# A new order in the first steps of a fused attention and feed-forward kernel, and x1's transposes moved ahead of the state's matmuls

### Which function is being tuned?

```python
def rms_norm(x, gamma):
    n = jnp.sqrt(jnp.sum(x * x, axis=-1, keepdims=True))
    return gamma * (x / jnp.maximum(n, 1e-12)) * x.shape[-1] ** 0.5

def attention(x, gamma, w_q, w_kv, w_out):       # 8 heads of 16
    normed = rms_norm(x, gamma)
    q, k, v = ...                                # projections, by head
    q, k = phi(q * 16 ** -0.5), phi(k)           # phi(a) = [1, a, a_i * a_j / sqrt(2)], 273 features
    kv_state = jnp.einsum('bhnd,bhne->bhde', k, v)
    k_sum = jnp.sum(k, axis=2)
    den = jnp.einsum('bhnd,bhd->bhn', q, k_sum)
    out = jnp.einsum('bhnd,bhde->bhne', q, kv_state) / jnp.maximum(den, 1e-5)[..., None]
    return out @ w_out                           # heads side by side

def ffn(x):
    h = silu((x @ w1.T) * s1) * ((x @ w2.T) * s2)    # 128 -> 512
    h = gelu((h @ h1.T) * hs1)                       # 512 -> 512
    h = gelu((h @ h2.T) * hs2)                       # 512 -> 512
    return (h @ w3.T) * s3                           # 512 -> 128

x1 = layernorm(x + attention(x, ...))
out = layernorm(x1 + ffn(x1))
```

### What was edited?

Steps 0 and 1: the check of the weights' low bits is cut in five parts instead of six, and the first of them is a maximum taken by VectorE. Its sum over partitions (a matmul) goes ahead of project_out(1), and VectorE's reduction to lo_sum goes ahead of phi_k_main(1, 0) and sum_x1(1, 0). TensorE gets matmuls whose result nobody reads (keep_busy: one of 256 columns, four of 512) around project_out(1). The first half of q_lo(1) goes ahead of norm_scale(0).

Step 2: sums_of_q(1, 0 to 2) and rest_of_q(1, 0) go ahead of transpose_x1(1), ScalarE's squares follow, Silu's table is loaded in step 1, and the square of batch 2 and its sum move behind the gate.

Steps 2 to 15: transpose_x1 moves from the middle of layer3(t, 3) to directly ahead of state(t), x1_hi behind square_sums(t, 6) on ScalarE, and x1_lo behind the last norm_scale on VectorE. In step 16 transpose_x1 stands behind layer3(t, 3), x1_hi behind the last gelu, and x1_lo ahead of norm_scale.

The diff, with unchanged stretches left out:

```diff
--- before.py
+++ after.py
@@ ...
     ("b3", FFN, 3), ("yT", TAIL, 0), ("two0", FFN, 1), ("two1", FFN, 2), ("two2", FFN, 3), ("two3", FFN, 0),
-    ("three0", FFN, 1), ("three1", FFN, 3), ("three2", FFN, 2), ("x1T", MIDDLE, 0), ("three3", FFN, 1), ("y", FFN, 3))
+    ("three0", FFN, 1), ("three1", FFN, 3), ("three2", FFN, 2), ("three3", FFN, 1), ("x1T", MIDDLE, 0), ("y", FFN, 3))
@@ ...
-        half = KT * HID // 2
-        CHECKS = ((0, o3, 0), (o3, oh1, 1), (oh1, oh1 + half, 2), (oh1 + half, oh2, 2), (oh2, oh2 + half, 3),
-                  (oh2 + half, WN, 3))
+        middle_of_rest = oh1 + 3 * N + 5 * N // 2
+        CHECKS = ((0, o3, 0), (o3, oh1, 1), (oh1, oh1 + 3 * N, 2), (oh1 + 3 * N, middle_of_rest, 3),
+                  (middle_of_rest, WN, 3))
         w_hi = sb("w_hi", [P, WN], F32R)
@@ ...
         w_hi_ready = [sem(f"w_hi_ready{part}") for part in range(4)]
-        lo_sums_ready, lo_sums_added, lo_sum_ready = (sem(n) for n in ("lo_sums_ready", "lo_sums_added", "lo_sum_ready"))
+        first_lo_ready, lo_sums_ready, lo_sums_added, lo_sum_ready = (
+            sem(n) for n in ("first_lo_ready", "lo_sums_ready", "lo_sums_added", "lo_sum_ready"))
         sq_ready, ss_ready, ssc_ready, rn_ready, xn_ready = (
@@ ...
+        def low_bits(a, b):
+            return w_raw[:, a:b].bitcast(mybir.dt.uint16).rearrange("p (n two) -> p n two", two=2)[:, :, 0]
+
         def products(eng, j):
@@ ...
                             pe.wait_ge(w_hi_ready[part], 1)
+                        sums_of_q(1, 0)
+                        sums_of_q(1, 1)
+                        rest_of_q(1, 0)
+                        sums_of_q(1, 2)
                         transpose_x1(1, 0)
-                        sums_of_q(1, 0)
                     if ffn:
 ...
                     if is_step(t, 2):
-                        sums_of_q(1, 1)
-                        rest_of_q(1, 0)
+                        sums_of_q(1, 3)
                     if ffn:
 ...
                     if is_step(t, 2):
-                        for f in (2, 3, 4):
-                            sums_of_q(1, f)
+                        sums_of_q(1, 4)
                         rest_of_q(1, 1)
@@ ...
                         layer3(t, 3, (0, 1), in_full)
-                    if middle:
+                    if front:
+                        sums_of_q(t, 4)
+                    if ffn:
+                        layer3(t, 3, (2, 3), in_full)
+                    if is_step(t, B):
                         transpose_x1(t, 1 - par)
                     if front:
-                        sums_of_q(t, 4)
-                    if ffn:
-                        layer3(t, 3, (2, 3), in_full)
-                    if front:
                         rest_of_q(t, 1)
@@ ...
                         sums_of_q(t, 6)
+                        if middle:
+                            transpose_x1(t, 1 - par)
                         state(t)
@@ ...
                 project_q(1)
+                pe.wait_ge(lo_sums_ready, len(CHECKS) - 1)
+                pe.wait_ge(first_lo_ready, 1)
+                nc.tensor.matmul(fps[0:1, 3, 0:len(CHECKS)], half_c, lo_sums[:, :], start=True, stop=True)\
+                    .then_inc(lo_sums_added, 1)
+                keep_busy(256)
                 pe.wait_ge(w_out_loaded, 16)
                 project_out(1)
-                pe.wait_ge(lo_sums_ready, len(CHECKS))
-                nc.tensor.matmul(fps[0:1, 3, 0:len(CHECKS)], half_c, lo_sums[:, :], start=True, stop=True)\
-                    .then_inc(lo_sums_added, 1)
+                for _ in range(4):
+                    keep_busy(N)
@@ ...
                 a, b, part = CHECKS[n]
-                act.wait_ge(ffn_w_loaded[part], 16 * LOADS[part])
-                if n > 0:
-                    act.wait_ge(lo_sums_ready, n)
+                for loaded in range(1, part + 1):
+                    act.wait_ge(ffn_w_loaded[loaded], 16 * LOADS[loaded])
+                if n > 1:
+                    act.wait_ge(lo_sums_ready, n - 1)
                 unused = hid[1][1][:, :, :].rearrange("p k n -> p (k n)")
-                low = w_raw[:, a:b].bitcast(mybir.dt.uint16).rearrange("p (n two) -> p n two", two=2)[:, :, 0]
-                nc.scalar.activation(unused[:, 0:b - a], low, ACT.Copy, accum_out=lo_sums[:, n:n + 1])\
+                nc.scalar.activation(unused[:, 0:b - a], low_bits(a, b), ACT.Copy, accum_out=lo_sums[:, n:n + 1])\
                     .then_inc(lo_sums_ready, 1)
@@ ...
                 if is_step(t, 2):
-                    square_sums(1, 0)
+                    square_sums(1, 2)
                     silu(t, 0)
-                    square_sums(1, 1)
-                    square_rest(1, 0)
+                    square_sums(1, 3)
                     silu(t, 1)
-                    square_sums(1, 2, 3, 4)
+                    square(2, 0)
+                    square_sums(1, 4)
                     square_rest(1, 1)
@@ ...
                     copy_kv(t, 3)
-                if is_step(t, 1):
-                    weights_low_bits(5)
                 if ffn:
@@ ...
                     gelu(t, 0, 3)
-                if front and not is_step(t, 1):
+                if is_step(t, 1):
+                    load_table(ACT.Silu)
+                if front:
                     square_sums(t, 0, 1)
 ...
                     gelu(t, 1, 0)
-                if front and not is_step(t, 1):
+                if front:
                     square_rest(t, 0)
-                    square_sums(t, 2)
                 if is_step(t, 1):
                     x1_hi(t)
+                elif front:
+                    square_sums(t, 2)
                 if ffn:
                     gelu(t, 1, 1)
-                if front and not is_step(t, B - 1):
+                if front and not is_step(t, 1) and not is_step(t, B - 1):
                     square(t + 1, 1 - par)
 ...
                     gelu(t, 1, 2)
-                if middle and not is_step(t, 1):
-                    x1_hi(t)
                 if front and not is_step(t, 1):
@@ ...
                 if is_step(t, 0):
-                    weights_low_bits(1)
                     weights_low_bits(2)
 ...
                     square_sums(t, 6)
-                if middle:
+                if middle and not is_step(t, 1):
+                    x1_hi(t)
+                if middle and not is_step(t, 1):
                     load_table(ACT.Silu)
@@ ...
             square(0, 0)
-            weights_low_bits(0)
+            weights_low_bits(1)
             act.wait_ge(consts_loaded, 16)
@@ ...
-            def q_lo(t):
+            def q_lo(t, *groups):
                 bank = bank_of(RING, "qT")
-                dve.wait_ge(q_hi_ready, 2 * t + 1)
-                nc.vector.tensor_tensor(qT[0][64:P, :], ring[0:64, bank, :], qT[0][0:64, :].bitcast(F32), ALU.subtract)\
-                    .then_inc(q_lo_ready, 1)
-                dve.wait_ge(q_hi_ready, 2 * t + 2)
-                nc.vector.tensor_tensor(qT[1][0:64, :], ring[64:P, bank, :], qT[1][64:P, :].bitcast(F32),
-                                        ALU.subtract).then_inc(ring_free[bank], 1)
+                if 0 in groups:
+                    dve.wait_ge(q_hi_ready, 2 * t + 1)
+                    nc.vector.tensor_tensor(qT[0][64:P, :], ring[0:64, bank, :], qT[0][0:64, :].bitcast(F32),
+                                            ALU.subtract).then_inc(q_lo_ready, 1)
+                if 1 in groups:
+                    dve.wait_ge(q_hi_ready, 2 * t + 2)
+                    nc.vector.tensor_tensor(qT[1][0:64, :], ring[64:P, bank, :], qT[1][64:P, :].bitcast(F32),
+                                            ALU.subtract).then_inc(ring_free[bank], 1)
@@ ...
                     gate_mult(t, 1)
+                if is_step(t, 2):
+                    sum_squares(2)
                 if front:
@@ ...
                 if front:
-                    q_lo(t)
+                    q_lo(t, 0, 1)
                 if ffn:
@@ ...
                     gelu_tile(t, 1, 2)
-                if middle:
-                    x1_lo(t)
                 if front and not is_step(t, B - 1):
 ...
                     gelu_tile(t, 1, 3)
+                if is_step(t, B):
+                    x1_lo(t)
                 if tail:
 ...
                     norm_scale(t - 3, z, zmv, zrstd, zmv_ready, zrstd_ready, o_b, out_ready)
+                if middle and not is_step(t, B):
+                    x1_lo(t)
@@ ...
                 x_lo(0)
+                a, b, part = CHECKS[0]
+                dve.wait_ge(ffn_w_loaded[part], 16 * LOADS[part])
+                nc.vector.tensor_reduce(lo_sums[:, 0:1], low_bits(a, b), AX.X, ALU.max).then_inc(first_lo_ready, 1)
                 phi_k_main(0, 0)
                 phi_k_main(0, 1)
-                q_lo(0)
+                q_lo(0, 0, 1)
                 phi_k_main(0, 2)
@@ ...
                 normalise(1)
-                phi_k_main(1, 0)
-                sum_x1(1, 0)
                 dve.wait_ge(lo_sums_added, 1)
```

(8 more changed lines are left out.)

### What does the profiler show before the change?

One profiled execution on the slowest core, in us unless ns is written; L12 is line 12 of the kernel. 1 busy time (PEld: TensorE's weight loads), 2 busy tenths in 40 slices (PEclk: granted clock), 3 DMA queues, 4 the chain that ended last, 5 costly groups with the idle time before them and its releaser, 6 DMA issues.

```text
span 565.0 us, 11465 instructions
## 1 busy us (share of the span) xinstructions
PE 540.5 (96%) x3598; PEld 408.8 (72%) x3598; DVE 456.5 (81%) x981; ACT 461.5 (82%) x958; POOL 159.5 (28%) x246
## 2 busy tenths in 40 slices
PE   6849999999999999999999999999999999999994
PEld 3536887778688787868778786877878687786772
DVE  4875869878797997878798887879888787968764
ACT  5847798888979788897979889797988979787773
POOL 4541414123151422315142231514222241400000
PEclk9878999999999999999999999999999999999998
DMA  8000000000000000000000000000000000000000
GB/s 282 10 21 1 20 2 1 21 19 20 20 19 19 0 19 19 19 19 19 19 0 19 19 19 19 19 19 0 19 18 19 19 19 19 1 19 1 20 1 37
DMA packets 7367, 12.26 MB, mean 22 GB/s; under 512 B 817, under 2 KB 1841, under 8 KB 7345
## 3 DMA queue, kind: packets, MB, share of 16 engines
q1 hardware_dynamic: 7056, 11.86, 6.3%
q10 hardware_dynamic: 288, 0.10, 0.1%
HBM read 7.77 MB, written 4.19 MB: 21 GB/s over the span
## 4 chain that ended last, share of the span: by engine, by line
PE 88%; issue 4%; ACT 3%; DVE 2%; POOL 1%; DMA 0%; POOLq 0%; DVEq 0%; ACTq 0%
PE fps L427 28%; PE fps L430 27%; PE ring L364 6%; PE ring L394 5%; PE ring L344 5%; PE ring L318 4%; PE ring L403 3%; PE ring L411 2%; PE ring L325 2%; PE fps L472 1%; PE fps L419 1%; PE ring L305 1%; PE ring L351 1%; PE ring L374 1%; DVE h L919 1%
## 5 line engine op out<-in xcount | busy, mean ns | idle before, releaser
L427 PE MATMUL fps<-hid_hi,w_hi 128*128 128x512 f32 x576 | 229.6, 399 | 0.0
L430 PE MATMUL fps<-hid_lo,w_hi 128*128 128x512 f32 x576 | 227.0, 394 | 1.3 <-DVE hid_lo L933 0.9
L700 ACT ACTIVATE hid_hi<-fps,col 128x512 fp32r<-128x512 f32 x128 | 90.4, 706 | 54.3 <-PE fps L430 54.3
L430 PEld LDWEIGHTS fps<-hid_lo,w_hi 128*128 128x128 f32 x576 | 108.3, 188 | 25.7 <-DVE hid_lo L933 2.5
L427 PEld LDWEIGHTS fps<-hid_hi,w_hi 128*128 128x128 f32 x576 | 108.3, 188 | 25.0 <-issue 3.4
L933 DVE TENSOR_TENSOR hid_lo<-fps,hid_hi 128x512 fp32r<-128x512 f32 x128 | 88.2, 690 | 31.5 <-ACT fps L702 29.9
L702 ACT ACTIVATE fps<-fps,col 128x512 f32<-128x512 f32 x128 | 86.6, 677 | 0.0
L651 ACT ACTIVATE phiT<-ring 128x512 f32<-128x512 f32 x127 | 77.2, 637 | 2.8 <-PE ring L344 1.7
L919 DVE SCALAR_TENSOR_TENSOR h<-fps,col,gate_zo 128x512 f32<-128x512 f32 x64 | 47.9, 748 | 38.4 <-ACT gate_zo L687 33.9
L253 DVE TENSOR_TENSOR phi_k<-phi_k 128x896 f32<-128x896 f32 x64 | 69.2, 1086 | 1.4 <-ACT v_one L624 1.3
L344 PE MATMUL ring<-qT,sel 128*128 128x512 f32 x128 | 53.7, 427 | 2.2 <-ACT v_one L624 2.0
(11 more groups left out here) (99 smaller groups left out, 898.5 us busy)
## 6 DMA issues: line engine op xcount, KB each, us to landing
x_b<-in_x SPq DMA_DIRECT2D x16, 256.0 KB, 2.6
out<-gate_zo SPq DMA_DIRECT2D x16, 256.0 KB, 2.0
w_raw<-in_h SPq DMA_DIRECT2D x2, 1024.0 KB, 9.1
w_raw<-in_w SPq DMA_DIRECT2D x3, 256.0 KB, 3.9
sel_raw<-in_sel SPq DMA_DIRECT2D x1, 320.0 KB, 5.0
w_qkv_raw<-in_w_kv SPq DMA_DIRECT2D x1, 128.0 KB, 2.7
const<-in_consts ACTq DMA_DIRECT2D x1, 92.0 KB, 3.1
w_qkv_raw<-in_w_q SPq DMA_DIRECT2D x1, 64.0 KB, 2.8
```

The source lines that it names most:

```text
L427: nc.tensor.matmul(fps[:, bank, :], w[:, o:o + P], hi, start=start, stop=False)
L430: return nc.tensor.matmul(fps[:, bank, :], w[:, o:o + P], lo, start=False, stop=stop)
L700: nc.scalar.activation(hid[1 - layer][0][:, m, :], fps[:, bank, :], ACT.Gelu, scale=scale)\
```

### How fast was the old version?

| what | value |
|---|---|
| time, median of 3 runs | 568.25 us (566.63 to 568.55) |
| time of the profiled execution | 566.78 us |
| its span in the profile | 565.0 us |
| TensorE matmuls busy | 540.5 us (96%) |
| VectorE busy | 456.5 us (81%) |
| ScalarE busy | 461.5 us (82%) |
| GpSimd busy | 159.5 us (28%) |
| share of TensorE in the chain that ended last | 88% |

### Faster or slower?

Change in run time: -0.32%.

The changed kernel takes 565.76 us (median; 563.70 to 568.47) against 567.06 us (566.63 to 569.19) for the kernel before in the same session. The ratio is 0.9968, with a 95% interval from 0.9956 to 0.9980: about 1.8 us faster (567.06 x 0.0032). 563.2 us was predicted.

The account below looks back on a forecast made before the run. It took TensorE to idle in the fill and to be the limit in the steady steps. 568.25 - 4 (fill) - 1.2 (steady steps) = 563.0 us; it predicted 563.2 us, range 560.5 to 566.6.

Parts of the forecast that it names:

- 4 us from the fill: Steps 0, 1 and start of 2: about 2 us from the earlier branch and x1 halves, about 2 from the clock.
- 1.2 us from the steady steps: Steady steps: moving x1's transposes directly ahead of the state's matmuls saves 0.09 us in each of 14 steps.
- the 2 us given to it: Fill: lo_sum about 3 us earlier lets TensorE restart sooner; with x1 halves, about 2 us.
- what was given to them: Fill: keep-busy matmuls fill TensorE's gap and hold its clock up, about 2 us.
- much of that stretch at full clock: After TensorE's idle gap in the fill: much of the half-clock stretch runs at full clock, about 2 us.
- the saving of 0.09 us a step: Behind x1's transposes the next matmul took 0.32 us, usually about 0.23; ahead of the state this falls away.
- just arrive: End of each steady step: x1_lo, made last on VectorE with total work unchanged, should be ready for layer 1.
- The warning given in the forecast: Steady steps: x1_lo late, layer 1 waits 0.5 us in each of 14 steps, 7 us more, 570 us; slower: 0.07.

### Why was the prediction wrong in size, and what the change really did?

The forecast was 563.2 us, 5 us faster; the kernel became 0.32% faster, 1.8 us. The direction was right. It was the sum of two terms, 4 us from the fill and 1.2 us from the steady steps.

The main cause of the outcome: the new fill (steps 0, 1 and the start of 2) gives 3.7 us, mainly because lo_sum, the number on which TensorE branches, is written earlier, and the steady steps give 1.1 us of it back, because x1_lo, which makes the low half of x1 and is now VectorE's last operation in the step, ends too late for layer 1 of the next step. With the steady steps put back to the old order the changed kernel took 563.19 us (ratio to before 0.9934, interval 0.9912 to 0.9956). With the steady change alone in the kernel before, it took 568.24 us against 567.32 (1.0019, 1.0005 to 1.0033). The two ratios make 0.9953, and 0.9968 was measured, which lies inside the joint uncertainty. In both pairs the period, the time of one steady step, was 32.88 or 32.89 us with the new steady order and 32.77 or 32.78 with the old one.

**The fill, forecast 4 us: right in size (3.7 us), though its parts were not as forecast.** The reasoning was that TensorE began step 2 4.4 us after lo_sum and not when x1 was there, that lo_sum would come about 3 us earlier, and that unread matmuls would keep the clock up. In a variant of the changed kernel with x1_lo one place earlier (0.9918 of the kernel before), putting lo_sum back behind the first layernorm's statistics cost 4.2 us by the medians (0.9992, interval 0.9978 to 1.0005, so nothing of the gain was left that shows) and 2.7 us by the traces, and TensorE again started 4.3 us after lo_sum. Leaving out the unread matmuls of the same variant cost about 1.8 us by the medians (0.9950, with intervals that overlap) and 0.8 us by the traces. So the earlier branch was worth more than the 2 us given to it, with what the longer pause does to the clock counted in, and the unread matmuls, at 0.8 to 1.8 us, about what was given to them or less. The two don't add up to the variant's gain (6.0 us by the medians against 4.7); that a shorter pause also shortens the time at half clock may be the reason, and is not shown. That the sum came so near to 4 us is in part luck.

Two things in the fill had not been seen. ScalarE's copy of the state of batch 0 stood behind two sums of low bits; with one of them moved to VectorE it came earlier, in the run with the old steady steps and below it before:

```profile
21.34 0.43 ACT L633 ACTIVATE st<-ring 128x306 f32<-128x306 f32 x1
```

```profile
22.02 0.41 ACT L624 ACTIVATE st<-ring 128x306 f32<-128x306 f32 x1
```

Counted from the state's first matmul that is 0.41 us (2.36 us, before 2.77), and the normed x of batch 1 comes 0.5 us earlier after that of batch 0 (14.8 us in four variants, before 15.3). And the transposes of x1 were put behind a feature matmul that waits 1.16 to 1.18 us for VectorE's second half of q's low part, so a part of the branch's gain is not collected: from the trace of the kernel before to that of the changed one lo_sum comes 3.5 us earlier after the normed x of batch 1, the transposes only 0.8 us and layer 1 1.3 us.

**The clock, forecast "much of that stretch at full clock": true in some executions only.** In the profiled execution of the changed kernel the clock fell to 0.50 from 40 to 45 us as before, and had also fallen in the state's matmuls of step 0, which took 4.03 us instead of 2.29. That fall in step 0 is seen in one more of the six traces with the same order there, at 4.16 us; the four others and both with the old fill have 2.29. In the run with the old steady steps the clock from 40 to 45 us was 0.74, and the stretch from layer 1 to the state of batch 1 took 4.80 us, against 5.82 in the changed kernel's trace and 6.70 before. Eight of the changed kernel's twenty executions had a mean clock of 0.990 or more and took 563.7 to 564.8 us; the other twelve took 565.5 to 568.5. None of the 42 executions of the kernel before that ran beside the variants had more than 0.987. The Trainium skill, in "TensorE: Matmul & The Clock Gate", section "What's actually happening", says that the number of matmuls at the low clock differs from run to run of one kernel. The executions here agree: the mean clock of the changed kernel was anywhere from 0.982 to 0.995.

**The steady steps, forecast 1.2 us saved: wrong, they cost 1.1 us.** This step failed, twice over: the saving of 0.09 us a step was 0.02 to 0.03, and x1_lo, which was to "just arrive", makes layer 1 wait.

First, the switch. It was reckoned that behind x1's transposes the next matmul is late by 0.09 us, and that this falls away directly ahead of the state. The 0.09 us did fall away, and 0.1 us at the entry to the state with it, which before took 0.33 us:

```profile
208.38 0.40 PE L344 MATMUL ring<-qT,sel 128*128 128x512 f32 x1
...
208.71 2.29 PE L364 MATMUL ring<-phi_k,v_one 128*32 128x153 f32 x64
```

But the four transposes then took 0.53 us up to the state's first matmul instead of 0.35. Net saving: 0.02 to 0.03 us a step, 0.3 to 0.4 us in all.

Second, x1_lo. It was argued that VectorE's work is the same and x1_lo takes the end of it, with 0.32 us left, so that it should just arrive. Of the 0.32 us between VectorE's end and layer 1, 0.15 us goes to the release, from the end of the writer to the start of its reader (x1_lo ended at 211.52, layer 1 began at 211.67, and the same 0.15 us stands in all twelve steps from 4 to 15). And VectorE's end came 0.26 us nearer to the time at which layer 1 could have begun (211.58): most of it because the operation on the last gelu ahead of it waited 0.15 us for ScalarE, and norm_scale, which scales the output of the second layernorm, took 1.92 us instead of 1.84. So layer 1 began 0.09 us late, and its next matmul followed after 0.33 us instead of 0.23. That made 0.19 us in this step; on the average the cost was 0.13 us a step. The period went from 32.77 to 32.88 us. With x1_lo one place earlier and nothing else changed it was 32.75 us and the kernel took 563.04 us, 0.9918 of the kernel before. The warning given in the forecast, that layer 1 would wait 0.5 us a step, named the right wait at about four times its size.

A smaller cost stands at the end, where step 16 had a new order too: the last layer 1 came 0.69 us after the matmul before it, where it was 0.34 before, once in the kernel.

The trace of the variant with x1_lo one place earlier shows both parts at once: layer 1 follows the matmul before it after 0.23 us and its next matmul after 0.23 us, with the transposes still ahead of the state.

That VectorE's work is the same was the weak premise: its time is not. The norm_scale ahead of x1_lo ran while GpSimd wrote xn, the normed x of the next batch, and took 1.92 us; behind x1_lo, clear of xn, it took 1.11 us. So the variant gains twice: x1_lo no longer stands behind norm_scale, and norm_scale no longer meets GpSimd's work. VectorE's busy time on the page fell from 459.7 to 449.5 us with that one move:

```profile
PE 544.8 (97%) x3608; PEld 411.4 (73%) x3608; DVE 449.5 (80%) x982; ACT 459.7 (82%) x954; POOL 157.8 (28%) x246
```

The Trainium skill, in "SBUF — State Buffer", section "Who interferes with whom", says that VectorE and GpSimd share one pair of ports, which tensor_scalar on SBUF operands may take and which goes to whoever starts first for the whole instruction. The traces agree: 1.92 us overlapped, 1.11 us alone, in every steady step.

What stays open is how the fill's gain divides between the earlier branch and the clock, since medians and single traces differ, and how much of the lead of the variant with x1_lo earlier over the kernel with the old steady steps (0.9918 and 0.9934, overlapping intervals) is real; by the periods it is 0.03 us a step. Open too is whether the new order makes the clock's fall in step 0 likelier (two of six traces, against none of two with the old fill), which cost 1.9 to 2.0 us where it happened.

### What carries over to other kernels?

Of a slack read between the end of an operand and the start of its reader the release has to be taken off (here 0.15 us of 0.32), and what is left has to bear every wait and overlap that the new order brings to the writer. Where an engine is busy all the time, compare the period of a step and the spacings between starts, not idle time: 0.13 us a step showed nowhere as a wait. A profiled execution can hide the gain of a change in the fill, so ask first how its clock went. A number on which an engine branches is an operand like any other, with a delay of its own (4.3 us here), so write it as early as its inputs allow.

### What did the runs show of the hardware?

- From the end of the reduction that writes lo_sum to TensorE's first matmul in the branch it took 4.2 us (before) and 4.3 us (with lo_sum late again), though the operands were there 2.0 and 3.6 us before it. TensorE's load of the number took 0.49 us of that.
- Four transposes of 128x128 took 0.35 us up to the next matmul where a rounded (fp32r) 128x512 one followed, which itself then took 0.32 us to its successor instead of 0.23; directly ahead of the state's unrounded 32-column matmuls they took 0.53 us.
- VectorE's four tensor_scalar operations of 128x128 took 1.11 us alone and 1.83 to 1.92 us while GpSimd multiplied x.
- A matmul that waited for VectorE's x1_lo started 0.15 us after its end, in all twelve steady steps.
- With five matmuls that nobody reads, up to about 36.2 us, the clock was 0.99 from 35 to 40 us in the changed kernel, against 0.55 in the kernel before and 0.50 and 0.54 in two variants without them. It did not last through the two pauses that followed (1.18 us for q_lo, 1.50 us for x1_lo): from 40 to 45 us it was 0.50, and 0.66 and 0.74 in two variants with the same first two steps.
